# Attention and expert stages rewritten, with all row transposes of the next tile behind those of the hidden layer

### Which function is being tuned?

```python
x = x + _L0_gnn_ref(_layernorm(x), W, a, src, dst)      # attention over edges
x = x + _L0_ffn_ref(_layernorm(x)[None], ...)[0]        # 8 experts, one per row
x = x + _L1_gnn_ref(_layernorm(x), src, dst, ...)
x = x + _L1_ffn_ref(_layernorm(x)[None], ...)[0]

# _L0_gnn_ref, h = x @ W
e = exp(-leaky_relu(al[src] + ar[dst], 0.1))
rowsum = segment_sum(e, src)
out = elu(segment_sum(e[:, None] * h[dst], src) / (rowsum[:, None] + EPS))

# _L0_ffn_ref
probs = softmax(x_flat @ w_gate + b_gate)
route_p, route_idx = max(probs), argmax(probs)
h = relu(x_flat @ W1[e] + b1[e])                        # 1024 -> 512
y = h @ W2[e] + b2[e]                                   # 512 -> 1024
out = y[route_idx, arange(n)] * route_p[:, None]
```

### Which lines change?

In the attention phase the pipeline with loops becomes a plain order of calls: the first tile's weights are made in two halves, GpSimd sums the weights in place of VectorE, and the turning, the gate and the rank of earlier tiles stand between the matmul blocks of an attention tile. Each tile's slot is computed as it is routed, in a region of its own for each expert (CAP slots), and GpSimd scatters the normed rows there. Zeros are stored to all of y meanwhile, and the first expert's weights are loaded at the fifth tile. The expert phase clears the 128 slots behind each expert's rows, then loops over each expert's tiles with plain loads of rows. Its weights, rows and hidden values are split in a high and a low part, and every product becomes three f32r matmuls; one buffer holds the split weights. The bias is one matmul of 16 rows with a chooser. Edge blocks are turned in 25 groups of four between the experts. In a tile, the eight transposes of the next tile's rows stand behind the four of the hidden layer.

```diff
...
+        def pieces(t):
+            return [(0, T // 2), (T // 2, T)] if t == 0 else [(0, T)]
+        def through(t, n=None):
+            return (t + 1 if t else 0) + (len(pieces(t)) if n is None else n + 1)
...
+                if t == 4:
+                    for raw, source in zip(g.expert_raw, expert_sources):
+                        sp.dma_start(raw[:], source[0].rearrange("(k p) m -> p k m", p=P)).then_inc(s_w_raw, 16)
...
+                for s in range(2 * t, min(2 * t + 2, g.slot_tiles)):
+                    sp.wait_ge(s_zero, 1)
+                    sp.dma_start(g.y_dram[s * P:(s + 1) * P, :], zero[:]).then_inc(s_cleared, 16)
...
+            def put(t):
+                dve.wait_ge(s_rank, t + 1)
+                link = chain(dve, s_slot, t, 3)
+                link(dve.tensor_tensor(place[:], ps_rank, region[:], ALU.add))
+                link(dve.tensor_tensor_reduce(placed[:], place[:], g.chosen[:, t, :], 1.0, 0.0, ALU.mult, ALU.add, g.slot_f[:, t:t + 1]))
+                link(dve.tensor_tensor(slot_to[:, t:t + 1], g.slot_f[:, t:t + 1], beyond[:, t:t + 1], ALU.add))
...
+            def add_up(t):
+                half = T // 2
+                pool.wait_ge(s_product, through(t))
+                pool.tensor_tensor(part[:], leaky[:, t % 2, 0:half], leaky[:, t % 2, half:T], ALU.add).then_inc(s_sum4, 1)
+                pool.wait_ge(s_sum4, 3 * t + 1)
+                pool.tensor_tensor(part[:, 0:2], part[:, 0:2], part[:, 2:4], ALU.add).then_inc(s_sum4, 1)
+                pool.wait_ge(s_sum4, 3 * t + 2)
+                pool.tensor_tensor(part[:, 0:1], part[:, 0:1], part[:, 1:2], ALU.add).then_inc(s_sum4, 1)
+                pool.wait_ge(s_sum4, 3 * t + 3)
+                if t >= 2:
+                    pool.wait_ge(s_attended, t - 1)
+                pool.tensor_tensor(total[:, t % 2, :].unsqueeze(1), part[:, 0:1], part[:, 4:5], ALU.add).then_inc(s_total, 1)
...
+            def scatter(t):
+                pool.wait_ge(s_slot, 3 * t + 3)
+                pool.indirect_dma_start(g.sorted_dram, bass.IndirectOffsetOnAxis(slot_to[:, t:t + 1], 0),
+                                        normed[:, t % SLOTS, :], None).then_inc(s_scatter[t % SLOTS], 16)
...
+                between = {0: [], 5: [], 7: [], 9: []}
+                if t + 2 < T:
+                    between[0].append(lambda: left(t + 2))
+                if t >= 2:
+                    between[5].append(lambda: rank(t - 2))
+                if t:
+                    between[7].append(lambda: turn(t - 1))
+                    between[9].append(lambda: gate(t - 1))
+                attend(t, between)
+            turn(T - 1)
+            rank(T - 2)
+            gate(T - 1)
+            rank(T - 1)
...
+            def load_weights(e):
+                sp.wait_ge(s_w1, K * e)
+                sp.dma_start(w1_raw[:], w1[e].rearrange("(k p) m -> p k m", p=P)).then_inc(s_w1_raw, 16)
+                sp.wait_ge(s_w2, KM * e)
+                sp.dma_start(w2_raw[:], w2[e].rearrange("(k p) d -> p k d", p=P)).then_inc(s_w2_raw, 16)
...
+            sp.wait_ge(s_tails[0], 16)
+            load_rows(0)
+            sp.wait_ge(s_plan, PLAN)
+            for e in range(1, X):
+                sp.wait_ge(s_tails[e], 16)
+            sp.wait_ge(s_turn, 1)
+            load_rows(sp.value_load(base_i[0:1, 1:2], min_val=0, max_val=X * CAP - P))
+            load_edges(0)
...
+            pool.wait_ge(s_plan, 2)
+            for e in range(X):
+                pool.indirect_dma_start(g.sorted_dram, bass.IndirectOffsetOnAxis(tail_to[:, e:e + 1], 0), zero[:], None).then_inc(s_tails[e], 16)
...
+            for e in range(1, X):
+                pool.reg_add(used, used, tiles_of(pool, e - 1))
+                pool.wait_ge(s_w1_raw, 16 * e)
+                pool.wait_ge(s_hidden, used)
+                pool.wait_ge(g.always, 1)
+                for k in range(K):
+                    pool.tensor_copy(w1_t[:, 0, k, :], w1_raw[:, k, :]).then_inc(s_w1_high, 1)
+                pool.wait_ge(s_w2_raw, 16 * e)
+                pool.wait_ge(s_y, used)
+                pool.wait_ge(g.always, 1)
+                for k in range(KM):
+                    pool.tensor_copy(w2_t[:, 0, k, :], w2_raw[:, k, :]).then_inc(s_w2_high, 1)
...
-            chosen = g.chosen[:].rearrange("p t e -> p (t e)")
-            pe.wait_ge(s_real, 2)
-            pe.matmul(ps_turn[:, 0:T * X], before[:], chosen, start=True, stop=True)
-            pe.matmul(ps_turn[:, HALF:HALF + T * X], g.ones[:], chosen, start=True, stop=True).then_inc(s_sums, 1)
-            for n in range(groups):
+            pe.sem_inc(s_relu, 1)
+            pe.sem_inc(s_y_taken, 1)
+            pe.sem_inc(s_y_out, 16)
+            pe.matmul(ps_hidden[:, 0:X], g.ones[:], g.filled[:], start=True, stop=True).then_inc(s_total, 1)
+            def turn_rows(a, b):
+                for k in range(a, b):
+                    last = pe.transpose(ps_turn[:, k * P:(k + 1) * P], rows[:, k * P:(k + 1) * P], g.ident[:])
+                return last
+            def turn_edges(n):
                 if n >= 2:
                     pe.wait_ge(s_edges_t, n - 1)
-                for b in range(K * n, min(K * n + K, blocks)):
-                    t, j = b // T, b % T
+                for b in range(GROUP * n, min(GROUP * n + GROUP, blocks)):
+                    t, j = divmod(b, T)
                     pe.wait_ge(s_edges_in[t // 2], 16)
-                    last = pe.transpose(ps_y[:, n % 2, (b - K * n) * P:(b - K * n + 1) * P], edges_in[:, t, j * P:(j + 1) * P], g.ident[:])
+                    last = pe.transpose(ps_edges[:, n % 2, (b - GROUP * n) * P:(b - GROUP * n + 1) * P], edges_in[:, t, j * P:(j + 1) * P], g.ident[:])
                 last.then_inc(s_edges_turn, 1)
...
+            for e in range(X):
+                count = tiles_of(pe, e)
+                pe.wait_ge(s_w1, K * (e + 1))
+                with pe.Fori(0, count):
+                    pe.reg_add(nth, nth, 1)
+                    pe.reg_add(after, after, 1)
+                    pe.reg_add(loaded, loaded, 16)
+                    pe.wait_ge(s_rows_t, nth)
+                    pe.wait_ge(s_relu, nth)
+                    pe.matmul(ps_hidden[:], chooser[:, e, :], b1_t[:], start=True, stop=False)
+                    for k in range(K):
+                        last = products(pe, ps_hidden[:], lambda s, k: rows_t[:, s, k, :], lambda s, k: w1_t[:, s, k, :], k, False, k == K - 1)
+                    last.then_inc(s_hidden, 1)
+                    pe.wait_ge(s_rows, loaded)
+                    pe.wait_ge(s_relu, after)
                     for k in range(KM):
-                        last = pe.matmul(ps_y[:, p, a:a + HALF], hidden_t[:, k, :], w[:, 0, k, a:a + HALF], start=False, stop=(k == KM - 1))
-                last.then_inc(s_y, 1)
-            pe.sem_inc(s_relu, 1)
-            pe.sem_inc(s_b1, 1)
-            pe.sem_inc(s_b2, 1)
-            pe.sem_inc(s_hidden_taken, 1)
-            pe.sem_inc(s_y_taken, 2)
-            pe.wait_ge(s_place, PLACE)
-            pairs = pe.value_load(pairs_i[0:1, 0:1], min_val=0, max_val=(S - full) // 2) + full // 2
-            pipeline(pe, S, [(turn_hidden, 2), (turn, 0), (first, 1), (second, 2)], pairs)
+                        last = pe.transpose(ps_hidden_t[:, k * P:(k + 1) * P], hidden[:, k * P:(k + 1) * P], g.ident[:])
+                    last.then_inc(s_hidden_turn, 1)
+                    turn_rows(0, K).then_inc(s_turn, 1)
+                    pe.wait_ge(s_y_taken, nth)
+                    for a in range(0, D, HALF):
+                        pe.matmul(ps_y[:, a:a + HALF], chooser[:, e, :], b2_t[:, a:a + HALF], start=True, stop=False)
+                    pe.wait_ge(s_w2, KM * (e + 1))
+                    pe.wait_ge(s_hidden_t, nth)
+                    for k in range(KM):
+                        last = products(pe, ps_y[:], lambda s, k: hidden_t[:, s, k, :], lambda s, k: w2_t[:, s, k, :], k, False, k == KM - 1)
+                    last.then_inc(s_y, 1)
+                for n in groups_of[e]:
+                    turn_edges(n)
...
```

More of the change, by code:

```diff
@@ L22 @@
 SBUF_TOP = 229344
+BIASES = 21
 ROUND = 12582912.0
@@ L794, in _ @@
[L794 to L807, removed]
@@ L821, in finish, with low, invert @@
+            def low(t):
+                for n, (a, b) in enumerate(pieces(t)):
+                    dve.wait_ge(s_high, through(t, n))
+                    dve.tensor_tensor(weights[:, t % 2, 1, a:b], leaky[:, t % 2, a:b], weights[:, t % 2, 0, a:b].bitcast(F32), ALU.subtract).then_inc(s_weights, 1)
+            def invert(t):
+                p = t % 2
                 dve.wait_ge(s_attended, t + 1)
-                link = chain(dve, s_inv, t, 2, 2)
+                link = chain(dve, s_inv, t, 2)
@@ new lines, in _ @@
+            add_sides(0)
+            add_sides(1)
+            low(0)
+            for t in range(T + 2):
+                if 1 <= t <= T:
+                    invert(t - 1)
+                if t == 0:
```

(169 more changed lines are left out.)

705 lines of the change are left out of this document (350 added, 355 removed).

### What does the profiler show before the change?

The page is one execution under the profiler, slowest core; times in us unless marked ns, Lnnn a source line. Parts: engine busy times, 40 slices in busy tenths (PEclk is TensorE's granted clock), DMA queues, the critical chain, the costliest instruction groups (busy, mean ns, idle before and its releaser), DMA issues. The chain is left out here.

```text
span 1731.4 us, 19096 instructions
## 1 busy us (share of the span) xinstructions
PE 1422.8 (82%) x6442; PEld 1102.7 (64%) x6443; DVE 814.9 (47%) x1090; ACT 497.7 (29%) x924; POOL 112.0 (6%) x120
## 2 busy tenths in 40 slices
PE   5787756889732699995899999999988999859728
PEld 4566645777631344442677888887866888759727
DVE  7767656877540022222644422244655444434474
ACT  3998852333332211111211311131121001011210
POOL 2112112111001100000000000000000000000000
PEclk9998977989855699997899999999998999969959
DMA  5121113333159545556665543345556444180003
GB/s 177 38 62 56 47 31 96 104 104 125 58 232 217 177 153 180 216 192 236 202 233 197 213 181 140 128 149 217 200 182 225 142 150 140 52 352 1 0 0 119
DMA packets 90678, 247.67 MB, mean 143 GB/s; under 512 B 9581, under 2 KB 36481, under 8 KB 83295
## 3 DMA queue, kind: packets, MB, share of 16 engines
q1 hardware_dynamic: 83455, 222.07, 37.2%
q0 software_dynamic: 3488, 11.54, 2.1%
q10 hardware_dynamic: 3648, 12.92, 2.0%
HBM read 166.40 MB, written 80.11 MB: 142 GB/s over the span
## 5 line engine op out<-in xcount | busy, mean ns | idle before, releaser
L169 PE MATMUL sage_ps_own<-w_sage,sage_feat_t 128*128 128x512 f32 x1920 | 451.3, 395 | 11.1 <-DMA sage_feat_t<-nodes_t_dram 7.4
L169 PEld LDWEIGHTS sage_ps_own<-w_sage,sage_feat_t 128*128 128x128 f32 x1920 | 363.9, 190 | 88.3 <-DMA sage_feat_t<-nodes_t_dram 8.6
L1923 PE MATMUL sage_ps_sum<-neighbours,sage_counts 128*128 128x512 f32 x800 | 187.4, 393 | 0.0
L1923 PEld LDWEIGHTS sage_ps_sum<-neighbours,sage_counts 128*128 128x128 f32 x800 | 150.8, 190 | 31.1
L169 PE MATMUL attend_ps_h<-hidden,attend_weights 128*128 128x512 f32 x600 | 151.9, 415 | 6.3 <-DVE attend_weights L807 6.3
L567 ACT ACTIVATE gh_steps<-gh_iota,gh_step_at 128x128 f16<-128x128 f16 x500 | 148.8, 391 | 13.6 <-issue 13.6
L169 PEld LDWEIGHTS attend_ps_h<-hidden,attend_weights 128*128 128x128 f32 x600 | 119.2, 200 | 35.3 <-DVE attend_weights L807 6.5
L169 PE MATMUL gh_ps_h<-w_gnn,gh_normed_t 128*128 128x512 f32 x480 | 134.5, 435 | 8.0 <-DVE gh_normed_t L410 2.9
L169 PEld LDWEIGHTS gh_ps_h<-w_gnn,gh_normed_t 128*128 128x128 f32 x480 | 98.7, 213 | 30.7 <-POOL w_gnn L353 3.9
L491 DVE SCALAR_TENSOR_TENSOR gh_row_hot<-gh_row_t,col_id 128x640 f16<-128x640 f32 x100 | 77.4, 836 | 46.8 <-issue 46.8
L2235 PE MATMUL ffn_ps_gate_up<-ffn_w_t,ffn_normed_t 128*128 128x384 f32 x480 | 90.1, 348 | 3.0 <-DMA ffn_w_t<-w_turned_dram 3.0
(11 more groups left out here) (298 smaller groups left out, 1582.6 us busy)
## 6 DMA issues: line engine op xcount, KB each, us to landing
expert_w_t<-in_L_ffn_W SPq DMA_DIRECT2D x16, 2048.0 KB, 10.5
sage_feat_t<-nodes_t_dram SPq DMA_DIRECT2D x30, 1024.0 KB, 5.9
sage_counts_raw<-turned_dram SPq DMA_DIRECT2D x20, 640.0 KB, 4.0
sage_x<-x_dram SPq DMA_DIRECT2D x20, 512.0 KB, 6.5
x_dram<-sage_x SPq DMA_DIRECT2D x20, 512.0 KB, 3.0
nodes_t_dram<-sage_feat_t SPq DMA_DIRECT2D x10, 1024.0 KB, 5.9
nodes_t_dram<-sage_out_t SPq DMA_DIRECT2D x10, 1024.0 KB, 4.0
w_turned_dram<-sage_turned_w SPq DMA_DIRECT2D x18, 512.0 KB, 4.2
```

Of the source, the lines that this page charges most:

```text
L169: last = pe.matmul(out[:, a:b], left(l, k), right(r, k)[:, a:b], start=start and n == 0, stop=stop and n == 2)
L1923: last = pe.matmul(ps_sum[:, a:a + HALF], left[:, j, :], nodes[:, j, r, a:a + HALF], start=start, stop=stop)
```

### What were the times without the change?

| | |
|---|---|
| Time, median of 3 | 1727.59 us (1725.54 to 1731.07) |
| Profiled execution, own time | 1733.47 us |
| Span of the profiled execution | 1731.4 us |
| TensorE (PE) busy | 1422.8 us (82%), 6442 instructions |
| VectorE (DVE) busy | 814.9 us (47%) |
| ScalarE (ACT) busy | 497.7 us (29%) |
| GpSimd (POOL) busy | 112.0 us (6%) |
| DMA | 247.67 MB, mean 143 GB/s |

### What was predicted before the run?

The prediction took TensorE to bound both phases, except where the expert phase starts. Its terms, 1727.6 - 60 (expert start) + 16 (expert loop) - 10 (attention start), gave about 1674 us; it predicted 1673 us, range 1630 to 1712.

### Faster or slower?

Run time went up by 2.6%.

The kernel took 1773.52 us (median of 4, 1768.31 to 1775.70), against 1729.15 us for the kernel before (median of 4): a ratio of 1.0255 with a 95% interval of 1.0225 to 1.0284. It is 2.5% slower; a gain of about 55 us was forecast and a loss of 44 us was measured.

The account below looks back on a forecast made before the run.

Parts of the forecast that it names:

- the expert loop: Twelve tiles of expert matmuls after the phase's start: about 226 us before, 242 us after, 16 us more.
- the start of the expert phase: Before the first expert matmuls: slots and scatter move into attention, 40 of 100 us remain, so 60 us fall away.
- the rest of that phase stays bound by TensorE: Attention after its first matmul: TensorE still sets the pace; only the first matmul's start, about 10 us earlier, gains time.
- f32r products and biases: Expert tiles: 51 f32r matmuls per tile at 0.25 us spacing, 12.6 us per tile, 151 us for twelve.
- waits for the hidden layer: Expert tiles: hidden transposes wait for ScalarE with nothing in front, about 1 us per tile, 12 us.
- seven changes of expert: Between experts: one split-weight buffer makes each wait for copies, 2 MB loads and edge stores, 5 us each, 35 us.
- The rival named in the forecast: Expert changes: GpSimd splitting costs 14 us each, tails delay first loads 15 us more; about 1752 us; slower had chance 0.05.

### Why was the prediction wrong?

**Main cause, as measured.** The kernel became slower because work on the critical path was put, twice, behind a wait for a store in an engine's queue. In attention, the load of the next edge counts stood in SyncE's queue behind a store that waits for the norm, behind a load that waits for that store, and behind two zero stores. VectorE's norm in turn waited for that load through GpSimd, and TensorE for VectorE. With that load alone issued ahead of the store, the time fell from 1773.5 to 1727.4 us. In the expert loop, ScalarE had to take the hidden layer behind copies of turned edges that wait for stores from two buffers. With four buffers and nothing else changed, the time fell from 1773.5 to 1729.2 us. With both, it was 1681.7 us against 1731.7 us for the kernel before. Each of the two is as large as the whole measured loss of 44 us, and their gains add. Of the 98 us between the forecast gain (54 us by its sum) and the measured loss, 77 us are attention and 25 us the expert loop; the start of the expert phase came out 4 us better than forecast.

**Right: the start of the expert phase.** The forecast was that slots computed during attention and rows stored in order would take 60 us off the stretch before the first expert product. It went from 92.1 to 28.4 us, 63.7 us less. Part of this moved and did not vanish: the 100 transposes of edges now stand in the expert loop, with 14.8 us of work and 8.8 us of waits. In what is left TensorE still waits 15.6 us, until VectorE has split the biases. The trace shows VectorE without idle time ahead of them: it comes to them at 581.35 us, behind the splits of the first expert's weights (4.91 and 4.62 us) and the chooser (2.56 us), and is done at 587.8 us. Splitting the biases first was not tried.

**Wrong: "the rest of that phase stays bound by TensorE".** This is the step that failed. Attention was put down for a gain of 10 us, from its earlier start. The start did come 6.8 us earlier, and the phase became 66.6 us longer. The forecast gave no reason for this sentence. It fitted the kernel before, where TensorE was busy 187.7 of 238.8 us in this phase, but the diff replaced the order of the queues. In the new order a counts load waits for a norm that waits, through GpSimd, for the counts load before. The step is then the length of that circle, 29.2 us, and no longer TensorE's 20 us, and TensorE waits 65.1 us for VectorE's routing. The parts of the 66.6 us, by runs: 41 us are the place of the counts load (305.5 to 264.2 us). About half of that, 21 us, already comes back when only the zero stores stand behind the counts load (284.4 us). Another 15 us are the residual sum behind the sums and the scatter in GpSimd's queue (258.0 to 243.0 us with the sum moved forward). The other 10 us are open; 6 us of them lie between two runs with the same attention code (264.2 and 258.0 us).

**The residual sum on GpSimd.** In GpSimd's queue each step has a product of 2.96 us, sums of 3.2 us, a scatter of 1.0 us and a residual sum of 2.35 us, under 10 us in all. That is far from filling a step of 20 us, which is why a count of busy time did not show the danger. Its delay did: VectorE waited 91.2 us for the residual sum in ten steps. The product's 1280 columns in 2.96 us are 2.3 ns per column. The Trainium skill (GPSIMD Engine Reference, Elementwise — side-by-side cycle accounting) states about 2.6 cycles per element for an operation with two inputs, at 1.2 GHz; that is an estimate of 2.2 ns, and the trace agrees within 7%.

**Mis-sized: the expert loop.** The forecast was 16 us more: 226 us before, and 242 us after, with 151 us of f32r products and biases, 12 us of waits for the hidden layer and 35 us for seven changes of expert. The loop took 41.5 us more (216.6 to 258.1 us). The waits for the hidden layer were 32.7 us, not 12 us. Six of them, 2.9 to 7.5 us long, came from ScalarE held by stores of edges. The forecast had stores of edges only as a cost of the change of expert. The products and biases took 178.4 us, not 151 us, for the forecast had put them at the spacing of a stretch without such waits; with four buffers they took 160.7 us. TensorE paid for the waits again in clock: a wait of 3.91 us was followed by 24 products in 8.02 us where the 24 before took 5.74 us, and over the loop the granted clock was 0.84. With four buffers the wait was 9.3 us, the clock 0.95, TensorE's busy time 24.1 us less, and the loop took about 214 us, less than before the change. The 35 us for changes of expert were too much. All other waits of TensorE in the loop, 8.8 us around the edge transposes and 3.5 us ahead of first products, were 12.3 us; with the stores out of the way, it waited 6.2 us in three of the changes for split weights.

**The rival named in the forecast** was a slow change of expert by GpSimd's splitting and late loads, with 1752 us. The time was above even that, and for another reason. GpSimd's copies do take 4.5 and 6 to 6.5 us per expert, but they run under TensorE's products. The order of the transposes, which gives the change its name, moved the time by about 6.5 us when it was turned round (1767.0 us), little more than the spread of the runs: the short waits for ScalarE were filled, and 8.2 us of waits for the split came in their place.

### What carries over to other kernels?

When a diff puts new work into the queue of an engine with much idle time, busy time is the wrong thing to read. Follow one step round: for each transfer or sum that a later step needs, list what stands ahead of it in its queue and what each of those waits for. If the list leads back to the step's own result, the step is as long as the circle. Issue the load for a later step ahead of the store of the present one, and give the copies that wait for stores enough buffers that work on the critical path never stands behind them.

### What did the runs show of the hardware?

- A wait of TensorE can cost more than its length. Behind waits of 2.9 to 7.5 us, 24 products took 7.8 to 8.3 us; behind waits of 0.78 us they took 5.7 us. In one such place the granted clock was 1.00 ahead of a wait of 3.91 us, 0.50 right behind it, and 0.69 over the next 24 products. When 23.4 us of waits for the hidden layer went, TensorE's busy time in the loop fell by 24.1 us as well, at a granted clock of 0.95 in place of 0.84, and the phase became 44.1 us shorter.
- A load of 640 KB of edge counts took 7.9 us to land with two zero stores of 512 KB issued just ahead of it, and 6.2 us with them just behind it. In the kernel before, which has no zero stores there, it took 5.0 us.
- VectorE and GpSimd slowed each other while they split the same weights. VectorE's subtractions of 128x1024 took 1.22 us each where ScalarE had made the high parts. The three that began while a GpSimd copy of 128x1024 ran took 2.03 to 2.06 us, and the last one, begun when GpSimd was done, 1.21 us. GpSimd's copies wait for nothing from VectorE: one begun just ahead of a subtraction took 1.04 us, and the two begun during one took 2.03 us.
